# Unrolled experts that take in the last layer norm, and row-grouped second matmuls in the grouped experts

## What was changed

In `groups_results` the zeroed buffer goes: a set's transposed weights are copied in one piece by ScalarE, one set ahead, and each small expert is multiplied over its own 32 partitions, with the four partition groups in turn. In `experts` the loop over experts is written out; four chunks of weights instead of five are made ahead; the first four tiles of rows are gathered whole and transposed on TensorE. `combine` goes as a phase: its residual rows are loaded over buffers of weights that the last block has finished with, the shift is added to them there by VectorE, the last results are handled tile by tile, and the layer norm follows in the same phase.

```diff
-        w2_t = sb("w2_t", [P, 2, 4, QPS, P])
+        w2_t = sb("w2_t", [P, 2, QPS, P])
...
                     sp.dma_start(w[:, j % WB], a["L0_ffn_W2"][NPS * j:NPS * (j + 1), bass.ds(c * P, P), :]
                                  .rearrange("e p f -> p e f")).then_inc(s_w[j % WB], 16)
-        @block.gpsimd
-        def _(g):
-            nc.gpsimd.memset(w2_t[:], 0.0).then_inc(s_z, 1)
         @block.scalar
         def _(act):
             copy = lambda out, src, s: nc.scalar.activation(out, src, ACT.Copy).then_inc(s, 1)
-            act.wait_ge(s_z, 1)
             with act.Fori(0, DC) as c:
+                def weights(j):
+                    act.wait_ge(s_wt, SETS * c + j + 1)
+                    act.wait_ge(s_w2, SETS * c + (j - 1 if j >= 2 else 0))
+                    copy(w2_t[:, j % 2].rearrange("p a d -> p (a d)"), p_a[:, j % 2, :], s_wte)
+                weights(0)
                 for j in range(SETS):
-                    n = SETS * c + j
-                    act.wait_ge(s_wt, n + 1)
-                    act.wait_ge(s_w2, 4 * SETS * c + (4 * j - 4 if j >= 2 else 0))
-                    for q in range(4):
-                        r = slice(F * q, F * q + F)
-                        copy(w2_t[r, j % 2, q].rearrange("p a d -> p (a d)"), p_a[r, j % 2, :], s_wte)
+                    if j + 1 < SETS:
+                        weights(j + 1)
+                    act.wait_ge(s_w2, SETS * c + j + 1)
...
             v.wait_ge(s_b, 16)
             with v.Fori(0, DC) as c:
                 for j in range(SETS):
-                    n = SETS * c + j
+                    v.wait_ge(s_w2, SETS * c + j + 1)
                     for q in range(2, 4):
-                        v.wait_ge(s_w2, 4 * n + q + 1)
                         nc.vector.tensor_copy(rows[:, NPS * j + q:NPS * (j + 1):4, :],
                                               p_w[:, q, :].rearrange("p (a n) -> p a n", a=QPS)).then_inc(s_w2e[q], 1)
...
                 def second(j):
                     n = SETS * c + j
+                    pe.wait_ge(s_wte, n + 1)
                     for q in range(4):
-                        pe.wait_ge(s_wte, 4 * n + q + 1)
                         pe.wait_ge(s_w2e[q], n)
-                        for e in range(QPS):
-                            last = mm(p_w[:, q, e * N:(e + 1) * N], w2_t[:, j % 2, q, e, :], k.inner[:, QPS * j + e, :],
+                    for e in range(QPS):
+                        for q in range(4):
+                            r = slice(F * q, F * q + F)
+                            last = mm(p_w[:, q, e * N:(e + 1) * N], w2_t[r, j % 2, e, :], k.inner[r, QPS * j + e, :],
                                       start=True, stop=True)
-                        last.then_inc(s_w2, 1)
+                    last.then_inc(s_w2, 1)
...
-    AHEAD = 5
+    AHEAD = 4
     LOOK = 2
     TURN = 5
-    SPLIT_NEXT = (2, 4, 9, 11, 13)
+    SPLIT_NEXT = (2, 4, 9, 11)
     BIAS_AT = 4
+    START = BLOCKS[0][1]
...
+        with ExitStack() as until_last:
+            early = lambda n, s: until_last.enter_context(nc.sbuf_tensor("e_" + n, s, F32R))
+            w1_h, w1_l = (early(n, [P, HC, DC, P]) for n in ("w1_h", "w1_l"))
+            w2_h, w2_l = (early(n, [P, HC, D]) for n in ("w2_h", "w2_l"))
+            rows_h, rows_l = (early(n, [P, DC, CAP]) for n in ("rows_h", "rows_l"))
+        x_parts = [sb("x_" + n, [P, HC, D]) for n in "hl"]
+        sum_parts = [sb("sum_" + n, [P, HC, D]) for n in "hl"]
...
-            if blk == 0 and 0 <= c and c + AHEAD < HC:
-                return c + AHEAD
+            if blk == 0 and 1 <= c <= HC - AHEAD:
+                return c + AHEAD - 1
...
         def each_expert(eng, body):
-            with eng.Fori(0, E - 1) as e:
-                body(e, False)
-            body(E - 1, True)
+            for e in range(E):
+                body(e, e == E - 1)
...
+            last = STEPS * (E - 1) + HC * LAST
+            sp.wait_ge(s_l1, last)
+            sp.dma_start(gamma[:], a["L1_ffn_ln_gamma"].partition_broadcast(P)).then_inc(s_vec, 16)
+            sp.dma_start(beta[:], a["L1_ffn_ln_beta"].partition_broadcast(P)).then_inc(s_vec, 16)
+            for b in range(B):
+                sp.wait_ge(s_l1, last + 2 * b + 2)
+                for t in (TPB * b, TPB * b + 2):
+                    sp.dma_start(x_at(t, 2),
+                                 k.x_rows[t * P:(t + 2) * P, :].rearrange("(c p) d -> p c d", p=P)).then_inc(s_x[b], 16)
+            sp.wait_ge(s_tile, BLOCKS[LAST][1])
+            sp.wait_ge(s_added, 16 * SLOT_TILES * E)
+            for b in range(B):
+                for t in (TPB * b, TPB * b + 2):
+                    sp.dma_start(sum_at(t, 2), k.sum_rows[t * P:(t + 2) * P, :].rearrange("(c p) d -> p c d", p=P)
+                                 ).then_inc(s_in[b], 16)
...
+            for n in range(START):
+                g.indirect_dma_start(y[:, n, :], None, k.normed_rows,
+                                     bass.IndirectOffsetOnAxis(ap=k.slots[:, n:n + 1], axis=0)).then_inc(s_start[n], 16)
...
+            for b in range(B):
+                g.wait_ge(s_stat, 2 * b + 2)
+                inverse_deviation(nc, g, k, rstd[:], moments[:, :, 1], var[:], s_var, b, s_rstd)
...
+            for n in range(2):
+                weights(0, n)
+            for n in range(START):
+                act.wait_ge(s_rt, n + 1)
+                copy(rows_h[:, :, n * P:(n + 1) * P], p_y[:, n, :].rearrange("p (b s) -> p b s", b=DC), s_rh)
+            for n in range(2, AHEAD):
+                weights(0, n)
             each_expert(act, body)
+            for b in range(B):
+                for half in range(2):
+                    t = TPB * b + 2 * half
+                    act.wait_ge(s_res, 2 * b + half + 1)
+                    act.dma_start(k.out[t * P:(t + 2) * P, :].rearrange("(c p) d -> p c d", p=P), sum_at(t, 2)).then_inc(s_out, 16)
...
+            def shift(b):
+                if b == 0:
+                    v.wait_ge(s_vec, 32)
+                    for vec in (gamma, beta):
+                        last = nc.vector.tensor_scalar(vec[:], vec[:], k.gate[:, 3:4], None, ALU.mult)
+                    last.then_inc(s_gated, 1)
+                    v.wait_ge(s_gated, 1)
+                v.wait_ge(s_x[b], 32)
+                for t in range(TPB * b, TPB * b + TPB):
+                    last = nc.vector.tensor_tensor(x_tile(t), x_tile(t), beta[:], ALU.add)
+                last.then_inc(s_shift, 1)
+            def last_results():
+                e, (first, tiles) = E - 1, BLOCKS[LAST]
+                n = SLOT_TILES * e + first
+                v.wait_ge(s_b2, 16 * e + 16)
+                v.wait_ge(s_weight, e + 1)
+                v.wait_ge(s_added, 16 * n)
+                for t in range(tiles):
+                    v.wait_ge(s_tile, t + 1)
+                    nc.vector.tensor_tensor(y[:, t, :], p_y[:, t, :], b2[:], ALU.add).then_inc(s_yb, 1)
+                    v.wait_ge(s_yb, n + t + 1)
+                    nc.vector.tensor_scalar(y[:, t, :], y[:, t, :], weight[:, first + t:first + t + 1], None,
+                                            ALU.mult).then_inc(s_y, 1)
+            def combined(b):
+                tiles = range(TPB * b, TPB * b + TPB)
+                v.wait_ge(s_in[b], 32)
+                layer_norm_stats(nc, v, stats, moments, lambda t: sum_tile(TPB * b + t), s_stat, 2 * b, k.gap[:])
+                v.wait_ge(s_stat, 2 * b + 2)
+                for t in tiles:
+                    last = nc.vector.scalar_tensor_tensor(sum_tile(t), sum_tile(t), moments[:, t % TPB, 0:1], gamma[:],
+                                                          ALU.subtract, ALU.mult)
+                last.then_inc(s_norm, 1)
+                v.wait_ge(s_rstd, b + 1)
+                v.wait_ge(s_norm, b + 1)
+                for t in tiles:
+                    last = nc.vector.scalar_tensor_tensor(sum_tile(t), sum_tile(t), rstd[:, t % TPB:t % TPB + 1], x_tile(t),
+                                                          ALU.mult, ALU.add)
+                    if t % 2:
+                        last.then_inc(s_res, 1)
+                v.wait_ge(s_res, 2 * b + 2)
...
+                    if last and blk == LAST and c >= 4 and c % 2 == 0:
+                        shift(c // 2 - 2)
...
+            last_results()
+            shift(B - 2)
+            shift(B - 1)
+            v.wait_ge(s_shift, B)
+            for b in range(B):
+                combined(b)
...
+                    if e == E - 1 and i == STEPS - 1:
+                        last.then_inc(s_tile, 1)
+                if not (e == E - 1 and i == STEPS - 1):
+                    last.then_inc(s_l2, 1)
...
+            for n in range(START):
+                pe.wait_ge(s_start[n], 16)
+                cols = y[:, n, :].rearrange("s (p b) -> s b p", b=DC)
+                for b in range(DC):
+                    last = nc.tensor.transpose(p_y[:, n, b * P:(b + 1) * P], cols[:, b], k.ident[:])
```

(103 more changed lines are left out.)

11 lines of the change are left out of this document (3 added, 8 removed).

## The program it belongs to

```python
# L0_ffn: 32 x 4 small experts (128 in all), 32 hidden units each; every group of 32 tokens
# gives each expert one token
inner = jax.nn.relu(jnp.einsum('bnesd,esdf->bnesf', permuted, W1) + b1)
result_permuted = jnp.einsum('bnesf,esdf->bnesd', inner, W2) + b2
result = jnp.einsum('bnesd,bntes->bntd', result_permuted, perm)
...
# L1_ffn: 8 experts, top 2, 1280 slots each, hidden 2048
h = jax.nn.silu(jnp.einsum('ecd,ehd->ech', disp, fc1_w) + fc1_b[:, None, :])
y = jnp.einsum('ech,ehd->ecd', h, fc2_w) + fc2_b[:, None, :]
...
res = hidden_states + combined.reshape(B, S, D)
mu = jnp.mean(res, -1, keepdims=True)
var = jnp.var(res, -1, keepdims=True)
return (res - mu) * jax.lax.rsqrt(var + 1e-05) * ln_gamma + ln_beta
...
x = x + jnp.tanh(g_ffn[1]) * _L1_ffn_ref(...)
```

## Baseline

| what | value |
|---|---|
| median time of 3 runs | 3262.64 us |
| profiled execution, its own time | 3264.88 us, span 3263.2 us |
| TensorE busy | 2869.9 us (88%) |
| VectorE busy | 1731.9 us (53%) |
| ScalarE busy | 807.2 us (25%) |
| `groups_results` | 615 to 870 us; TensorE busy 241.92 us of these 255 |
| one set of 16 small experts | a new one every 4.01 us |
| `experts`, first gather to last matmul | 1287.7 to about 3122.5 us |
| TensorE idle in a stretch of 230 us of `experts` (1560 to 1790 us) | 3.52 us |
| last stage, from its first load to the end | 3149.16 to 3263.2 us |
| one batch of the last stage, VectorE | 12.4 us; the last batch 10.36 us |

### One profiled run, no edit

One profiled execution on the slowest core, in us unless ns is written; L12 is line 12 of the kernel. 1 busy time (PEld: TensorE's weight loads), 2 busy tenths in 40 slices (PEclk: granted clock), 3 DMA queues, 4 the chain that ended last, 5 costly groups with the idle time before them and its releaser, 6 DMA issues. The chain is left out here.

```text
span 3263.2 us, 47956 instructions
## 1 busy us (share of the span) xinstructions
PE 2869.9 (88%) x16968; PEld 2391.3 (73%) x16968; DVE 1731.9 (53%) x3196; ACT 807.2 (25%) x1418; POOL 734.5 (23%) x854
## 2 busy tenths in 40 slices
PE   6999866799989973899999999999999999999920
PEld 5777745788856642788798898897897888988920
DVE  4555478556646657635535545445346355355239
ACT  2333223533312220312212212222122122122100
POOL 1111010000013213223223232232222231322125
PEclk9999998899987977899999999999999999999965
DMA  4000004421011161312413223223223123232045
GB/s 159 2 3 3 1 4 67 77 32 26 13 48 45 49 231 34 103 36 51 99 26 77 73 45 77 63 44 93 43 49 101 23 62 87 36 81 53 16 136 189
DMA packets 288158, 200.54 MB, mean 61 GB/s; under 512 B 154624, under 2 KB 222064, under 8 KB 287984
## 3 DMA queue, kind: packets, MB, share of 16 engines
q1 hardware_dynamic: 260592, 145.92, 15.9%
q0 software_dynamic: 21760, 41.97, 7.6%
q10 hardware_dynamic: 5632, 10.28, 0.9%
HBM read 143.04 MB, written 55.05 MB: 61 GB/s over the span
## 5 line engine op out<-in xcount | busy, mean ns | idle before, releaser
L1753 PE MATMUL e_p_h<-e_rows_h,e_w_h 128*128 128x384 f32 (+1 forms) x1536 | 546.0, 355 | 27.3 <-DVE e_rows_l L1667 27.3
L1677 DVE CAST e_hid_h<-e_hid 128x384 fp32r<-128x384 f32 (+1 forms) x384 | 148.6, 387 | 764.7 <-PE e_p_y L1772 568.1
L1755 PE MATMUL e_p_h<-e_rows_h,e_w_l 128*128 128x384 f32 (+1 forms) x1536 | 545.6, 355 | 0.0
L1754 PE MATMUL e_p_h<-e_rows_l,e_w_h 128*128 128x384 f32 (+1 forms) x1536 | 544.4, 354 | 0.0
L1770 PE MATMUL e_p_y<-e_w_h,e_hid_h 128*128 128x512 f32 x1280 | 502.6, 393 | 22.6 <-DVE e_hid_l L1679 22.4
L1772 PE MATMUL e_p_y<-e_w_h,e_hid_l 128*128 128x512 f32 x1280 | 505.7, 395 | 0.0
L1771 PE MATMUL e_p_y<-e_w_l,e_hid_h 128*128 128x512 f32 x1280 | 504.8, 394 | 0.0
L1556 POOL DMA_INDIRECT e_got<-normed_rows,e_index x320 | 322.7, 1008 | 89.4 <-issue 83.6
L1753 PEld LDWEIGHTS e_p_h<-e_rows_h,e_w_h 128*128 128x128 f32 x1536 | 289.5, 189 | 59.8 <-issue 28.0
L1551 POOL TENSOR_TENSOR e_pool_gap<-ones 128x1 f32<-128x1 f32 x184 | 49.3, 270 | 1235.3 <-DVE e_y L1695 828.0
L1754 PEld LDWEIGHTS e_p_h<-e_rows_l,e_w_h 128*128 128x128 f32 x1536 | 289.3, 188 | 31.2
(11 more groups left out here) (293 smaller groups left out, 4013.0 us busy)
## 6 DMA issues: line engine op xcount, KB each, us to landing
e_w_raw<-in_L_ffn_fc_w SPq DMA_DIRECT2D x512, 64.0 KB, 2.0
e_w_raw<-in_L_ffn_fc_w SPq DMA_DIRECT2D x128, 256.0 KB
x_resident<-in_x SPq DMA_DIRECT2D x8, 1024.0 KB
f_w<-in_L_ffn_W SPq DMA_DIRECT2D x32, 256.0 KB, 4.2
s_w<-in_L_ffn_W SPq DMA_DIRECT2D x32, 256.0 KB, 3.8
x_rows<-x_resident SPq DMA_DIRECT2D x8, 1024.0 KB, 4.3
normed_rows<-r_xn SPq DMA_DIRECT2D x8, 1024.0 KB, 4.5
sum_rows<-r_xn SPq DMA_DIRECT2D x8, 1024.0 KB, 6.6
```

The lines of the kernel that those rows point to most:

```text
L1677: nc.vector.tensor_copy(hid_h[:, bank, 0:w], hid[:, 0:w]).then_inc(s_hh, 1)
L1753: mm(o, hi, rows_h[:, b, cols], start=b == 0, stop=False)
L1754: mm(o, hi, rows_l[:, b, cols], start=False, stop=False)
L1755: last = mm(o, lo, rows_h[:, b, cols], start=False, stop=b == DC - 1)
```

## A guess before measuring

TensorE was taken to bound the grouped and large experts, then a chain through adds, loads and VectorE the end; 26 + 13 + 20 + 28 = 87 us, less some 4 for slips, gave 3180 us, range 3155 to 3208.

## Timing with the edit

New time over old: 0.9644, so faster.

The kernel after takes 3147.11 us (median, 3145.22 to 3151.04) against 3263.74 us for the kernel before: a ratio of 0.9644, with a 95% interval of 0.9627 to 0.966. That is 116.6 us less. The profiled executions have spans of 3263.2 and 3143.4 us, and 119.8 us lie between them.

The account below looks back on a forecast made before the run.

Parts of the forecast that it names:

- The grouped experts: Grouped experts: partition groups overlap, 32 matmuls take 1.4 us, a set 3.2 us instead of 4.01; about 26 us less.
- The low clock: Grouped experts: a clock that falls because TensorE idles in each set could take half of the 26 us gain.
- The start of the large experts: TensorE's 27.3 us wait for split rows ends about 13 us sooner, without rows and weights taking turns on VectorE.
- The seams between experts: Of TensorE's 22.4 us waits for split hidden values, 20 us go, as the fifth chunk's copy comes a step later.
- The end: After the last matmul: earlier first add, shorter way to the first statistics and cheaper batches, together 28 us less.
- The first add: At the end, the first add starts about 3 us sooner.
- From the last add to the first statistics: At the end: 22.6 us pass from the last add's issue; 11 less without the phase seam, with only 1 MB to fetch.
- The batches: Layer norm at the end: 10.4 us a batch instead of 12.4 without GpSimd's shift; 7 times 2 us, 14 less.
- the reading of the last batch: Last product, 3.46 us for four tiles, taken as showing a batch costs 10.4 us where GpSimd doesn't add the shift.
- the 4 us that were held back for slips: Whole kernel: some 4 us taken off the summed gain of 87 us.
- The way to a slower kernel: No overlap, copies exposed (46 us more), later weight chunks stalling block 0 of every expert: about 3281 us; slower's chance 0.02.

## Looking back

### Why the prediction was right in its signs and short in its size

The measured outcome, 116.6 us less, is a sum of separate gains, and two carry most of it. One is that matmuls over different groups of 32 partitions run at the same time: the grouped experts' edit by itself took the kernel from 3260.1 to 3217.3 us. The other is the end behind the last matmul, 44.9 us shorter, of which 29.2 us are VectorE's products freed of GpSimd: with GpSimd's additions taken out of the kernel before, and nothing else, the end shortened by 29.4 us.

- **The grouped experts: right mechanism, size too small.** The prediction read from an earlier stage that 1024 instructions over 32 partitions took 44.8 us, and expected 1.4 us for the 32 of a set and 3.2 us a set instead of 4.01, 26 us in all. Measured were 1.17 us, 2.66 us at the high clock, and 36.9 us. The copies of 1.29 us behind the matmuls are exposed, as was said, and are what bounds a set now. The low clock, for which half of the gain had been held open, was granted to some sets only: over the whole stage the mean was 0.92 after and 0.98 before. That the gain needs the overlap was shown by exchanging the two loops around the matmul, so that four in a row used the same partitions: 2.82 us for the 32 at the full clock against 1.17 us in turn, and 5.10 us against 2.09 us at a granted clock of 0.50. Even at the full clock a set then took 4.29 us, more than the 4.01 us before the change, and the kernel was back at 3266.9 us. Of the overlap itself the Trainium skill says: "Different tiles can execute LdWeights and Matmul in parallel" (TensorEngine Tiling (Array Packing), Tiling Modes, Key Properties), and warns under Performance Considerations that copying results out of PSUM may become the bottleneck. The traces agree with both: the order of issue alone moves the 32 matmuls between 1.17 and 2.82 us at the full clock, and TensorE now idles for 0.91 or 1.49 us before most sets until VectorE's copy is done.
- **The start of the large experts: right.** 13 us were forecast and 14.1 measured; TensorE's wait for split rows went from 27.3 to 4.0 us. It is the new way of the first rows that did it: with four chunks ahead as the only edit this stretch was 27.6 us instead of 27.8, and with the loop written out alone 26.5.
- **The seams between experts: near in size, wrong in reason.** The prediction took off 20 us because ScalarE had the fifth chunk's copies ahead of the silu; 16.5 us came, but through another edit than the one that was reckoned with, so that the size was near is luck. With four chunks ahead and the loop kept, the kernel did not change (ratio 1.0): 22.4 us of waits for hidden values became 21.0 us of waits for split weights. With the loop written out alone, the stretch from the first to the last matmul of the large experts fell by 24.4 us and the kernel from 3260.1 to 3235.3 us. What costs the seam is that VectorE issues nothing for some 3 us (2.9 to 3.3) where the loop jumps back, at six seams; at the seventh, where the loop is left, it goes on at once. Of the Trainium skill, Runtime: NRT & Kernel Launch, Instruction fetch mechanics, has a rule for it: a taken branch to a page that isn't loaded stalls until it is fetched, so kernels are better written out. The gap at the six jumps, and none where the loop is left, agree with it, but no run here shows the fetch itself, so that it is fetching stays argued. The kernel after got 16.5 us of the 24.4: it has its weight and row buffers in another place, and with that move added to the written-out loop the stretch was 1792.4 us instead of 1781.7 (1789.6 in the kernel after).
- **The end: the term that was mis-sized.** The prediction had three parts. The first add was to start 3 us sooner, measured 2.7. From the last add to the first statistics 11 us less were expected, measured 12.5. The batches were to give 7 times 2 us, 14 us, and gave 29.2. The failed step is the reading of the last batch, where four products took 3.46 us, as the cost without GpSimd. Only part of them was free: GpSimd made two of its additions from 3251.94 us on, beside that batch's products, for 3.26 us. A product with both inputs in the on-chip memory takes 745 ns undisturbed and had a median of 1470 ns beside the additions, so four cost 2.74 us and not 3.46. The first four products of each batch, for which the prediction took nothing off, took 3.77 us beside the additions and cost 2.77. With GpSimd's additions left out of the kernel before, a batch was 8.57 us, not 10.4. The Trainium skill, SBUF — State Buffer, SBUF: two separate sides, calls the pair of ports that VectorE and GpSimd share "an exclusive lock, not a bandwidth split", also for a VectorE operation with two inputs there against a GpSimd operation that reads it. The traces agree that the two engines hold each other up: in the middle of a batch VectorE began a product and GpSimd an addition every 1.67 us, and a product beside them took up to 1.75 us instead of 0.74. Whether they take turns whole or share the port was not separated here.
- **What the prediction did not have: 7.6 us in the second attention**, whose code nobody touched. Its time goes with the granted clock: 257.7 us at a mean of 0.79 in the kernel before, 250.1 us at 0.84 in the kernel after. A kernel with the grouped experts of before, its loop written out and its buffers moved, had it at 0.84 as well (249.4 us), so it can't be put down to the grouped experts' edit alone. What sets the clock there stays open, and with it whether these 7.6 us belong to the change.

The range failed because of two terms: the batches (15 us short) and the grouped experts (11 us short). Of the 37 us between the 83 us that were forecast and the 119.8 us between the profiled spans, they make 26, the second attention 7.6, and the 4 us that were held back for slips about the rest. The way to a slower kernel, partition groups that don't overlap, did not come true; with the loops exchanged, and the clock at 0.69 over the stage, all of the 116.6 us were gone.

### What to carry to other kernels

Matmuls over 32 partitions paid here only where consecutive ones used different partition groups: order the loops so, and then look at who copies the results out. Where GpSimd and VectorE both read two operands from the on-chip memory, compare the least and the median duration of VectorE's instruction, not one stretch that looks free. If the median lies far above the least, take the work away from GpSimd, even onto VectorE, if VectorE has time to spare elsewhere, as it had here beside the last block of the large experts. A hardware loop whose seam stands on the critical path is worth writing out before anything is reordered around it.

### What the runs showed of the hardware

- The order of issue alone changed 32 matmuls over 32 partitions from 1.17 to 2.82 us at a granted clock of 1.00, and from 2.09 to 5.10 us at 0.50.
- Four products of VectorE with both inputs in the on-chip memory took 2.74 us alone and 5.46 us beside GpSimd's additions.
- Where a hardware loop jumped back VectorE issued nothing for 2.9 to 3.5 us, in the kernel before and with four chunks ahead alike. Where the loop was left, and written out, it went on at once.
- Moving the weight and row buffers behind the small ones raised one layer-2 matmul from a mean of 390 to 397 ns, its least from 387 to 393 ns, and the stretch by 10.7 us. Why the place matters was not tried.
- An attention stage with the same code took from 249.4 to 264.6 us in the kernels of this study, at mean granted clocks from 0.84 to 0.76.
